# Two recurrent layers with experts: four end spaces instead of two, shared parts loaded ahead, three last sums on GpSimd

## The diff under test

The last set's four batches get a space each: batches 4, 5 and 6 use spaces 1, 2 and 3, and batch 7 uses space 0. Space 2 is a new tile and, for its shared part, `table`; space 3 lies in `zp`. In spaces 2 and 3 the sums are written over the shared part. A new stage YA loads the shared parts of the last set as soon as the shared experts and the mixer of the last batch are done and the last weights are asked for; YF loads the expert outputs alone. For batches 4, 5 and 6 GpSimd takes the last sum (`xz + z`). The sum of batch 3 stands ahead of batch 4 in the list. The estimates of YF (8 to 5.5) and FU change, and with them what the scheduler sees.

```diff
-    _k = int(SET_OF[1][_b] == NQ - 1 and (_b - SETS[-1][0]) % 2 == 0)
+    _k = (_b - SETS[-1][0] + 1) % 4 if SET_OF[1][_b] == NQ - 1 else 0
...
+ADDED_ON_POOL = SETS[-1][:-1]
...
-        "YF": "SP 8", "FS": "ACT 2.45 DVE 3.45", "FU": "ACT 1.05 DVE 2.48", "OU": "SP 2.8"}
+        "YF": "SP 5.5", "YA": "SP 2", "FS": "ACT 2.45 DVE 3.45", "FU": "ACT 1.05 DVE 2.48", "OU": "SP 2.8"}
...
+    if s == "FU" and i[0] in ADDED_ON_POOL:
+        return ("ACT", 1.05), ("DVE", 1.25), ("POOL", 2.4)
...
-        fin += [("FU", (k,)) for k in range(done, b)]
+        fin += [("FU", (k,)) for k in range(done, b + (b == SETS[-1][0] - 1))]
...
+        yy3 = sb("yy3", [P, T, 2 * P])
...
+        ain3 = table[:].rearrange("p (t n) -> p t n", n=P)
+        spare = zp[:].rearrange("p z t n -> p (z t n)")
+        yy4, ain4 = spare[:, 0:2 * S].rearrange("p (t n) -> p t n", n=2 * P), spare[:, 2 * S:3 * S].rearrange("p (t n) -> p t n", n=P)
+        ends = ((yy[:, :, 0:2 * P], ain[:], zr[:]), (yy2[:], ain2[:], zr2[:]), (yy3[:], ain3, ain3), (yy4, ain4, ain4))
...
+            def shared_in(b):
+
+                k, n, before = END_BUFFER[b]
+                if n:
+                    sp.wait_ge(fy_ready, before + 1)
+                for c in range(NC):
+                    sp.wait_ge(sh_out[c], 16 * (b + 1))
+                sp.dma_start(ends[k][1].rearrange("p t n -> p (t n)"), shd[b]).then_inc(yy_in[k], 16)
...
+                    if q < NQ - 1:
+                        shared_in(b)
+                    sp.dma_start(ends[k][0], yv[q][b - SETS[q][0]]).then_inc(yy_in[k], 16)
+                elif s == "YA":
+                    b = i[0]
+                    if b == SETS[-1][0]:
                         read_out(sp, "D1", (B - 1, 1))
+                        all_scattered(sp, NQ - 1)
+                        for c in range(NC):
+                            sp.wait_ge(sh_out[c], 16 * B)
+                    shared_in(b)
...
+                elif s == "FU":
+                    b = i[0]
+                    ts = slice(b * T, (b + 1) * T)
+                    pool.wait_ge(fx_ready, b + 1)
+                    g.tensor_tensor(xz[:, ts, :], xz[:, ts, :], ends[END_BUFFER[b][0]][2], ALU.add).then_inc(fx_added, 1)
...
+                    if b in ADDED_ON_POOL:
+                        v.tensor_tensor(z, z, res[:, ts, :], ALU.mult).then_inc(fx_ready, 1)
+                        continue
```

More of the change, by code:

```diff
@@ L192, in chains @@
             "turn": [("T3", (b, c)) for b in every for c in range(NC)], "rank": rank1, "lru": lru, "mlp1": mlp1,
-            "shared": [("SS", (b, c)) for b in every for c in range(NC)], "yf": [("YF", (b,)) for b in every],
+            "shared": [("SS", (b, c)) for b in every for c in range(NC)], "yf": [("YF", (b,)) for b in every], "ya": [("YA", (b,)) for b in SETS[-1]],
             "fin": fin + [("FU", (B - 1,))], "out": [("OU", (b,)) for b in every]}
@@ L384, in needs @@
         out = [(("E1d", (h1, LAST[h1])), "POOL")] + ([(("FS", (END_BUFFER[b][2],)), "DVE")] if END_BUFFER[b][1] else [])
-        last = B - 1 if END_BUFFER[b][:2] == (1, 0) else b
-        out += [(("CS", (B - 1,)), "DVE"), (("D1", (last, 1)), "DVE"), (("SS", (last, 0)), "SP"), (("SS", (last, 1)), "SP")]
+        out += [(("CS", (B - 1,)), "DVE")]
+        out += [(("YA", i), "SP")] if h1 == NQ - 1 else [(("D1", (b, 1)), "DVE"), (("SS", (b, 0)), "SP"), (("SS", (b, 1)), "SP")]
+    elif on == ("YA", "SP"):
+        out = [(("D1", (B - 1, 1)), "DVE"), (("SS", (B - 1, 0)), "SP"), (("SS", (B - 1, 1)), "SP"), (("LW", (NQ - 1, LAST[-1])), "SP")]
+        out += [(("FS", (END_BUFFER[b][2],)), "DVE")] if END_BUFFER[b][1] else []
     elif s == "FS":
@@ L392, in needs @@
     elif on == ("OU", "SP"):
-        out = [(("FU", i), "DVE")]
+        out = [(("FU", i), "POOL" if b in ADDED_ON_POOL else "DVE")]
     if s in ("U0", "U1", "SU") and e == "ACT":
@@ L469, in schedule @@
         for k in queue:
-            place[k] = tail[k] + PULL.get(p, 0.0)
+            place[k] = tail[k] + PULL.get(p, 0.0) + PULL.get(f"{p}.{k[1][0]}", 0.0)
         if not left[queue[0]]:
@@ L795, in fused_kernel @@
         wl_in, wl_ready = sem("wl_in"), sem("wl_ready")
-        yy_in = [sem(f"yy_in{k}") for k in range(2)]
+        yy_in = [sem(f"yy_in{k}") for k in range(4)]
         gl_ready, gate_th, gate_ready = sem("gl_ready"), sem("gate_th"), sem("gate_ready")
@@ L802, in fused_kernel @@
         sh_out = [sem(f"sh_out{c}") for c in range(NC)]
-        fy_scaled, fy_ready, fy_silu, fx_ready, stored = (sem(n) for n in ("fy_scaled", "fy_ready", "fy_silu", "fx_ready", "stored"))
+        fy_scaled, fy_ready, fy_silu, fx_ready, fx_added, stored = (sem(n) for n in ("fy_scaled", "fy_ready", "fy_silu", "fx_ready", "fx_added",
+                                                                                        "stored"))
         vector_step, pool_step, scalar_step = sem("vector_step"), sem("pool_step"), sem("scalar_step")
@@ L1014, in _ @@
                     k, n, before = END_BUFFER[b]
-                    if n == 0 and k == 0:
+                    if b == 0:
                         sp.wait_ge(f_ready, B)
-                    elif n == 0:
-                        read_out(sp, "D1", (B - 1, 1))
[L1019 to L1025, removed]
+                    if q < NQ - 1:
[4 more added lines that the diff above has]
+                    if b == SETS[-1][0]:
+                        read_out(sp, "D1", (B - 1, 1))
+                        all_scattered(sp, NQ - 1)
+                        for c in range(NC):
+                            sp.wait_ge(sh_out[c], 16 * B)
+                    shared_in(b)
                 elif s == "OU":
-                    sp.wait_ge(fx_ready, i[0] + 1)
+                    if i[0] in ADDED_ON_POOL:
+                        sp.wait_ge(fx_added, ADDED_ON_POOL.index(i[0]) + 1)
+                    else:
+                        sp.wait_ge(fx_ready, i[0] + 1)
                     sp.dma_start(ov[i[0]], xz[:, i[0] * T:(i[0] + 1) * T, :]).then_inc(stored, 16)
@@ L1766, in _ @@
                     k, n, _ = END_BUFFER[b]
-                    y = (yy, yy2)[k]
+                    y = ends[k][0]
                     act.wait_ge(yy_in[k], 32 * (n + 1) + (0 if k else 32 * B))
@@ L1774, in _ @@
                     act.wait_ge(fy_ready, b + 1)
-                    z = (zr, zr2)[END_BUFFER[b][0]]
-                    a_(z[:], z[:], ACT.Silu).then_inc(fy_silu, 1)
+                    z = ends[END_BUFFER[b][0]][2]
+                    a_(z, z, ACT.Silu).then_inc(fy_silu, 1)
         @block.vector
@@ L2367, in _ @@
                     q, n, before = END_BUFFER[b]
-                    y, a, z = ((yy, ain, zr), (yy2, ain2, zr2))[q]
+                    y, a, z = ends[q]
                     dve.wait_ge(yy_in[q], 32 * (n + 1) + (0 if q else 32 * B))
@@ L2376, in _ @@
                     dve.wait_ge(fy_scaled, b + 1)
-                    v.tensor_tensor(z[:], z[:], y[:, :, 0:P], ALU.add).then_inc(fy_ready, 1)
+                    v.tensor_tensor(z, z, y[:, :, 0:P], ALU.add).then_inc(fy_ready, 1)
                 elif s == "FU":
@@ L2380, in _ @@
                     ts = slice(b * T, (b + 1) * T)
-                    z = (zr, zr2)[END_BUFFER[b][0]]
+                    z = ends[END_BUFFER[b][0]][2]
                     dve.wait_ge(fy_silu, b + 1)
-                    do(v.tensor_tensor(z[:], z[:], res[:, ts, :], ALU.mult))
-                    v.tensor_tensor(xz[:, ts, :], xz[:, ts, :], z[:], ALU.add).then_inc(fx_ready, 1)
+                    if b in ADDED_ON_POOL:
+                        v.tensor_tensor(z, z, res[:, ts, :], ALU.mult).then_inc(fx_ready, 1)
+                        continue
+                    do(v.tensor_tensor(z, z, res[:, ts, :], ALU.mult))
+                    v.tensor_tensor(xz[:, ts, :], xz[:, ts, :], z, ALU.add).then_inc(fx_ready, 1)
 def kernel(**inputs):
```

## The program it belongs to

```python
for layer in (0, 1):
    xn = layernorm(x)
    s = mixer(xn)               # 0: linear attention + MLP; 1: linear recurrence + MLP
    g = silu(experts(xn))       # two of 8 experts per row; 1: plus two shared experts
    x = x + s * g

# the experts of layer 1
weights, indices = top_k(softmax(x @ gate_w + gate_b), 2)
routed = sum(weights[..., None] * gathered_expert_outputs, axis=2)
shared = swiglu_stacked(x, sw1, ..., sb3).mean(axis=0)
return shared + routed
```

## The kernel as it stood

| What | Value |
|---|---|
| Median of 3 runs | 1239.12 us (1236.44 to 1242.61) |
| Profiled execution, and its span | 1240.42 us, 1238.4 us |
| Busy: PE, DVE, ACT, POOL | 82%, 66%, 56%, 51% |
| Last indirect DMA: issue and landing | 1197.64 us, 2.26 us later |
| First scatters of the last tiles begin at | 1169.20, 1181.58, 1190.27 us |
| 1180 to 1199 us, 19 us: DVE busy, DMA share | 5.68 us, 0.34 |
| 1199 to 1207 us, 8 us: DVE busy, DMA share | 0.04 us, 0.76 |
| 1207 to 1216 us, 9 us: DVE busy, DMA share | 8.47 us, 0.81 |
| 1216 to 1226 us, 10 us: DVE busy, DMA share | 8.81 us, 0.92 |
| 1226 to 1239 us, 13 us: DVE busy, DMA share | 8.14 us, 0.43 |

### Profiler output for the unedited kernel

One profiled execution on the slowest core, in us unless ns is written; L12 is line 12 of the kernel. 1 busy time (PEld: TensorE's weight loads), 2 busy tenths in 40 slices (PEclk: granted clock), 3 DMA queues, 4 the chain that ended last, 5 costly groups with the idle time before them and its releaser, 6 DMA issues. The chain is left out here.

```text
span 1238.4 us, 21768 instructions
## 1 busy us (share of the span) xinstructions
PE 1009.7 (82%) x6457; PEld 877.6 (71%) x6457; DVE 813.2 (66%) x2614; ACT 696.5 (56%) x1313; POOL 637.4 (51%) x811
## 2 busy tenths in 40 slices
PE   3278678799999987689999979888999999978740
PEld 3277677588988875567778768777888888867640
DVE  6999887156755845458784686877565665664428
ACT  5245644947665545587886538583454644643314
POOL 0375537777755676443736372314724775455630
PEclk9588879799999988889999989999999999989975
DMA  9273256245433436734422236345532446896646
GB/s 307 82 142 119 68 175 187 80 148 153 139 90 112 136 89 218 237 109 144 162 81 76 82 112 206 114 152 178 148 121 80 129 149 200 301 307 213 218 158 221
DMA packets 114459, 190.15 MB, mean 154 GB/s; under 512 B 18008, under 2 KB 75368, under 8 KB 113640
## 3 DMA queue, kind: packets, MB, share of 16 engines
q1 hardware_dynamic: 96168, 151.17, 40.5%
q0 software_dynamic: 18176, 37.60, 8.8%
HBM read 130.92 MB, written 68.40 MB: 161 GB/s over the span
## 5 line engine op out<-in xcount | busy, mean ns | idle before, releaser
L1263 POOL DMA_INDIRECT ys<-yo,yidx x312 | 307.6, 986 | 336.1 <-DVE yo L2250 163.3
L1039 POOL DMA_INDIRECT xs<-zp,sli x256 | 259.2, 1012 | 181.6 <-DVE sli L1854 106.9
L1290 PEld LDWEIGHTS bank<-ew,hid 128*128 128x128 f32 x1248 | 158.1, 200 | 24.6 <-ACT hid L1690 10.8
L1290 PE MATMUL bank<-ew,hid 128*128 128x129 f32 (+1 forms) x1248 | 164.0, 285 | 13.9 <-ACT hid L1690 7.8
L1290 PE MATMUL bank<-lf,hid 128*128 128x128 f32 x1024 | 126.0, 284 | 13.7 <-DVE hid L2354 11.8
L1290 PEld LDWEIGHTS bank<-lf,hid 128*128 128x128 f32 x1024 | 123.5, 200 | 18.7 <-DVE hid L2354 9.7
L1699 ACT ACTIVATE hid<-bank,ew 128x256 f32<-128x256 f32 (+1 forms) x108 | 59.5, 568 | 109.5 <-PE bank L1282 85.3
L1477 PE MATMUL bank<-xt,ew 128*128 128x256 f32 (+1 forms) x216 | 80.9, 508 | 19.2 <-ACT hid L1690 7.1
L1280 PE MATMUL bank<-xhi,ew 128*128 128x256 f32 (+1 forms) x216 | 79.1, 366 | 18.3 <-DMA ew<-wall 9.3
L2245 DVE TENSOR_TENSOR yo<-bank,ew 128x258 f32<-128x258 f32 x78 | 31.3, 422 | 91.5 <-PE bank L1290 47.6
L2250 DVE TENSOR_TENSOR yo<-bank,ew 128x256 f32<-128x256 f32 (+1 forms) x54 | 29.3, 542 | 88.0 <-PE bank L1290 77.0
(11 more groups left out here) (369 smaller groups left out, 2435.0 us busy)
## 6 DMA issues: line engine op xcount, KB each, us to landing
ew<-wall SPq DMA_DIRECT2D x54, 706.0 KB
ew<-wall SPq DMA_DIRECT2D x54, 322.5 KB
xg<-xs SPq DMA_DIRECT2D x48, 260.0 KB, 3.2
yy<-ys SPq DMA_DIRECT2D x8, 1032.0 KB, 5.4
yy<-ys SPq DMA_DIRECT2D x8, 1024.0 KB, 6.0
xg<-xs SPq DMA_DIRECT2D x60, 130.0 KB, 3.1
ys<-yo,yidx POOLq DMA_INDIRECT x312
xs<-sel_in SPq DMA_DIRECT2D x32, 130.0 KB, 3.3
```

Source lines behind the costliest of these rows:

```text
L1039: g.indirect_dma_start(xs[SET_OF[layer][b]], bass.IndirectOffsetOnAxis(ap=sli[:, c, t:t + 1], axis=0), zp[:, n % ZR, k, :], None).then_inc ...
L1263: g.indirect_dma_start(ys[q], bass.IndirectOffsetOnAxis(ap=yidx[:, u % YR, j:j + 1], axis=0), yo[:, u % 2, j, 0:w], None).then_inc(ysd[u % ...
L1290: ins = mm(bank[:, o * n:(o + 1) * n], hid[:, h, j * P:(j + 1) * P], w(k), start=(k == 0), stop=(k == len(slots) - 1))
```

## Measured

Slower: a run takes 1.1% more time than it did.

The changed kernel takes 1252.44 us (median of 7 runs, 1247.24 to 1255.32), the kernel before 1239.11 us: a ratio of 1.0114, with a 95% interval of 1.009 to 1.0137. It is slower by some 14 us.

The account below looks back on a forecast made before the run. The end after the last scatter was taken as the bound, with loads waiting for two buffer pairs. An end 8.7 us shorter, against 1 us for early shared loads, gave 1231.5 us, 8 times in 10 between 1224 and 1240.

Parts of the forecast that it names:

- free work beside VectorE: In the end: GpSimd's three last sums finish behind VectorE's next batch, before the last store; no time charged.
- the order might shift: Ahead of the end: all engines' lists are remade and their order may shift earlier, by an unknown amount.
- The shorter end: After the last scatter: the end finishes at 1226.0 instead of 1234.7 us, 8.7 us less.
- VectorE become the limit: In the end: four batches' VectorE work adds to 19.8 us, about 20.5 with waits for ScalarE.
- the loads that wait for a free pair of buffers: In the end: two buffer pairs delay the third and fourth load; four spaces let all issue at about 1200.
- the early loading of 2 MB of shared parts: While the last tiles still scatter: these loads cost 1 us, with DMA at a share of 0.34.
- move for free: Batch 3's sum, 2.5 us in the end, moves ahead of it, where VectorE is mostly idle.
- The rival that the forecast named: Before the end: new order or early loads delay the last expert tile by a whole tile, ending about 1242 us.
- Slower by over 0.5%: Whole kernel: the outcome of a slowdown over 0.5%, given a chance of 0.08.

## Looking back

### Why the kernel became slower, and where the forecast failed

**The main cause is GpSimd's three sums.** With them back on VectorE, and every other list unchanged, the changed kernel went from 1.0114 to 1.0053 times the kernel before; its end, from the first load of expert outputs to the span's end, fell from 39.9 to 32.6 us. With the first set's load estimate put back as well, the same step went from 1.0107 to 1.0014. The forecast took these sums as free work beside VectorE: they were to end behind VectorE's next batch, before the last store. They did end before it, but they were not free. That is the step that failed most, in two ways.

1. The two engines did not work side by side. Three groups of VectorE's work took 4.27, 4.26 and 3.24 us instead of 2.19, 2.19 and 1.22 us: 6.2 us more, to save three sums of 1.2 us each. VectorE ended 31.5 us after the first load with GpSimd's help and 28.9 us without it, so this is 2.6 of the 7.3 us by which the end shrank. The chain of waits of the changed kernel shows one of the three groups (start, duration):

```profile
1219.27 0.71 DVE zp L2407 x2
1219.98 1.83 issue
1221.81 1.66 DVE zp L2407 x6
```

   After two of eight weighted sums VectorE stood still for 1.83 us, and went on when GpSimd's sum (1219.36 to 1221.74) was over. The Trainium skill, page "SBUF — State Buffer", section "SBUF: two separate sides", says that VectorE operations with two SBUF inputs and GpSimd operations share one port pair, which the first holds as an exclusive lock for its whole instruction. The trace agrees: the pieces have two SBUF inputs, and a group's delay (2.1 us) is most of GpSimd's 2.38 us, not a share spread over all eight pieces.

2. GpSimd's queue ends with a drain, which ended 9.2 us after its last indirect DMA before (at about 1207.8, in the shadow of the end) and 9.3 us after its last sum in the changed kernel. It then ended at 1245.1, when the last store had landed 4.2 us earlier, and the program waited for it: the other 4.7 of the 7.3 us lie behind VectorE's last sum. One memset of 0.10 us on GpSimd, put behind the last sum of the kernel before, made that kernel slower by the ratio 1.0048 (1.0026 to 1.0071), or 6 us. So for this part it is not the amount of work on GpSimd that counts, but that it works late.

**The second cause is the order of the lists.** The forecast said that the order might shift and put no price on it. The estimate of the load went from 8 to 5.5 for all eight batches, although the first set's four still loaded 1.5 MB with their shared part. The scheduler then placed those batches' sums ahead of pieces of expert tiles, and the engines, which follow their lists, stood at them: GpSimd had a pause of 13.77 us where it had 4.62. The kernel before with that one number changed took 1.004 times as long (1.0011 to 1.0068), with the same pause (13.41 us). That is some 5 us. Put back in the changed kernel, with GpSimd's sums left in, the estimate gave nothing that shows in the time (1.0107, 1.0058 to 1.0155, after 1.0114); with the sums on VectorE it gave 0.004 again (1.0053 to 1.0014).

Without both causes, GpSimd's sums and the estimate of the first set, the ratio was 1.0014 (0.9988 to 1.0039): together they account for the slowdown.

**The shorter end was there, but four spaces are the least part of it.** The forecast had VectorE become the limit, working without a gap, and the end 8.7 us shorter with three sums free; 8.7 - 3 x 1.2 = 5.1 us are left of that with the sums on VectorE. Measured: 32.6 us instead of 38.4, so 5.8 us: VectorE without a gap, and the size right. Of the 5.8 us, 2.3 come from the shared parts loaded early (the end is 34.9 us with them loaded late), 2.5 are batch 3's product and sum, which VectorE did in the end before, and only about 1 us is left for the spaces themselves. The forecast began with the loads that wait for a free pair of buffers. In the trace before VectorE was busy for 25.5 of the 27.8 us from its first weighted sum in the end to its last sum, and waited for the last load only this long:

```profile
1226.15 2.19 DVE L2373 SCALAR_TENSOR_TENSOR zr<-yy,w,ain 128x128 f32<-128x128 f32 x8 [1.14 <-DMA ain<-shd]
```

**It was taken back ahead of the end, by two terms that were too small.** The sizes that follow are read from one trace of each kernel. The first is the early loading of 2 MB of shared parts, put at 1 us. Between the scatters that stand at 1175.5 and 1197.6 us in the kernel before, while the last expert tiles run, four traces with these loads lost 1.9 to 5.3 us and three without them gained 0.7 to 2.4 us. They give back 2.3 us in the end, and with the loads late the time was no better (a ratio of 1.0024, 0.9997 to 1.0051), so their net cost stays open.

The second is the product and sum of batch 3. They were said to move for free, as VectorE is mostly idle ahead of the end. They went into the middle of the expert tiles instead, between two pieces of TensorE's chain. With them there TensorE waited 3.84 us for VectorE's hidden rows and then ran at a granted clock of 0.50 for 3.3 us; in three traces with this order 5.2 to 5.7 us were lost at that point, in two with the sum at the end none. The lists support this: without GpSimd's sums and with the first set's estimate put back, they differ from those of the kernel before, up to the last loads, only by this sum with its SiLU and its store, and by one small piece of TensorE that now stands three places later, behind this point. In the changed kernel itself the sum stands one tile earlier, and right behind it TensorE waits 3.65 us for hidden rows; the kernel before with only the estimate changed, whose sum is at the end, has no wait there. Still, no kernel was run with that sum alone moved, so its cost is not shown by a time.

The rival that the forecast named, a delay of the last expert tile by the new order or the early loads, came true as well: the last scatter came 5.5 us later than in the trace before, after a lead of 5.4 us at 1063. Slower by over 0.5% had a chance of 0.08, which was too small, and the larger cause, GpSimd's sums, was not named.

### What to carry to other kernels

Before work is given to an idle engine, look at what it shares with the busy one, and at what its queue still has to do when the program ends: both cost more here than the work saved. An idle share of an engine says nothing of the place in an ordered list; here 2.5 us of VectorE's work, put in front of a piece that TensorE waited for, went with a loss of 5.2 to 5.7 us. When an estimate in a scheduler's table is corrected for one case, check that all stages that use it are that case, and compare the lists before the times.

### What the runs showed of the hardware

A sum of 128 x 1024 floats on GpSimd took 2.38 us and made VectorE's work beside it 2.0 to 2.1 us longer each time. The third sum (from 1232.51) took 3.33 us, 0.95 us more than the others; VectorE's product, begun just before it, ran from 1232.42 to 1233.65 at its usual length. So in this case the engine that came later waited, whichever it was.

The drain at the end of GpSimd's queue ended 9.2 us after an indirect DMA, 9.3 us after a sum and 9.4 us after the start of a memset of 0.10 us. The records of waits name TensorE's queue for it; only the list of the last instructions names GpSimd.

After waits of 3.84 to 4.81 us in three traces, TensorE's granted clock was 0.50 (1.2 GHz) for the stretch that followed (3.3 to 4.0 us read): pieces of 512 columns took 0.63 us there, and 0.39 to 0.40 us at 1.00 (2.4 GHz) in the kernel before.
